# Order of the token rows behind the index weights, the residual's wait and the first attention weights

## The diff under test

The two raw tiles of the attention weights get a place of their own behind the experts' weights, and the first of them are loaded before the barrier that ends the experts' phase instead of behind it. In the index of batch 1, the load of a row tile and its wait for a scatter come one place later in SyncE's order, behind the next index weights, and the wait is for the scatter of the other buffer's earlier tile. VectorE's wait for the residual goes from ahead of head 0 to the first mixing, behind the residue of head 1.

```diff
@@ -269,8 +269,6 @@
 
 
         cursor[0] = REST
-        wh_raw = place("wh_raw", [P, 640])
-        wp_raw = place("wp_raw", [P, KQ, P])
         wh = pair("wh", [P, 640])
         wp = pair("wp", [P, KQ, P])
         HEADS = cursor[0]
@@ -287,6 +285,7 @@
         rinv = place("rinv", [P, NT])
         PT = pair("PT", [P, 3, 512])
         oT = place("oT", [P, 2, 512])
+        ATTENDED = cursor[0]
 
 
         cursor[0] = HEADS
@@ -297,7 +296,7 @@
         xo = place("xo", [P, NT, D])
         g_a = place("g_a", [P, NT, D])
         g_b = place("g_b", [P, NT, D])
-        assert cursor[0] <= nc.sbuf_base + SLAB
+        MIXED = cursor[0]
 
 
         cursor[0] = REST
@@ -312,6 +311,9 @@
         xe = place("xe", [P, 2, D])
         cursor[0] = max(cursor[0], WA)
         we = place("we", [P, NWR, 3 * D])
+        assert max(ATTENDED, MIXED) <= cursor[0]
+        wh_raw = place("wh_raw", [P, 640])
+        wp_raw = place("wp_raw", [P, KQ, P])
         assert cursor[0] <= nc.sbuf_base + SLAB
 
         def projection(c, u, part):
@@ -559,16 +561,31 @@
 
                 for part, there in zip(kept, kept_d):
                     sp.dma_start(plain(there[b]), plain(part)).then_inc(kept_out.sem, kept_out.step)
+
+                def token_rows(hp, u):
+                    sp.dma_start(rows[:, u, :], xn_d[hp * 2 + u]).then_inc(row_in[u].sem, row_in[u].step)
+
+                def next_head(hp, u):
+                    sp.wait_ge(wi_lo_ok.sem, wi_lo_ok.at(b * H + hp * 2 + u))
+                    sp.dma_start(wi_raw[:, u], io["wi"][hp * 2 + u + 2]).then_inc(wi_in[u].sem, wi_in[u].step)
+
                 if b == B - 1:
                     for u in range(2):
-                        sp.dma_start(rows[:, u, :], xn_d[u]).then_inc(row_in[u].sem, row_in[u].step)
-                with sp.Fori(0, PAIRS - 1) as hp:
+                        token_rows(0, u)
+                for u in range(2):
+                    next_head(0, u)
+                if b == B - 1:
+                    sp.wait_ge(row_sc[0].sem, row_sc[0].at(1))
+                    token_rows(1, 0)
+                with sp.Fori(1, PAIRS - 1) as hp:
                     for u in range(2):
-                        sp.wait_ge(wi_lo_ok.sem, wi_lo_ok.at(b * H + hp * 2 + u))
-                        sp.dma_start(wi_raw[:, u], io["wi"][hp * 2 + u + 2]).then_inc(wi_in[u].sem, wi_in[u].step)
+                        next_head(hp, u)
                         if b == B - 1:
-                            sp.wait_ge(row_sc[u].sem, row_sc[u].at(hp * 2 + 1))
-                            sp.dma_start(rows[:, u, :], xn_d[hp * 2 + u + 2]).then_inc(row_in[u].sem, row_in[u].step)
+                            sp.wait_ge(row_sc[1 - u].sem, row_sc[1 - u].at((hp - 1 + u) * 2 + 1))
+                            token_rows(hp + u, 1 - u)
+                if b == B - 1:
+                    sp.wait_ge(row_sc[1].sem, row_sc[1].at((PAIRS - 2) * 2 + 1))
+                    token_rows(PAIRS - 1, 1)
                 sp.wait_ge(kept_out.sem, kept_out.at((b + 1) * len(kept) - 1))
                 if b == B - 1:
 
@@ -588,8 +605,8 @@
                     block_loads(it, j, block_owner(it, j), range(KM), False)
             for j in range(TAIL):
                 block_loads(GROUPS, j, block_owner(GROUPS, j), range(KM), j == TAIL - 1)
+            first_weights()
             barrier(sp, 4)
-            first_weights()
 
             for b in range(B):
 
@@ -1373,7 +1390,6 @@
                 barrier(dve, 5 + 2 * b)
 
 
-                dve.wait_ge(xo_in.sem, xo_in.at(b))
                 for h in range(H):
                     j, n = h % 2, b * H + h
                     dve.wait_ge(ohi_ok.sem, ohi_ok.at(n))
@@ -1381,6 +1397,8 @@
                     if h % 2 and h < H - 1 or h == H - 2:
 
                         t = h // 2 if h % 2 else NT - 1
+                        if t == 0:
+                            dve.wait_ge(xo_in.sem, xo_in.at(b))
                         dve.wait_ge(g_in[t].sem, g_in[t].at(b * 2 + 1))
                         dve.scalar_tensor_tensor(xo[:, t, :], g_a[:, t, :], gates[:, 0, b * NT + t:b * NT + t + 1], xo[:, t, :], ALU.mult, ALU.add).then_inc(mix_ok.sem, mix_ok.step)
                         dve.wait_ge(mix_ok.sem, mix_ok.at((b * NT + t) * 2))
```

## The computation

```python
xn = _layernorm(x, axis=-1)
x = x + attn(xn, ...) + ffn(xn, ...)

# attn: index, selection, attention
qr = _rmsnorm(xn @ q_a_w.T, q_a_ln_w)
iq = rope(qr @ idx_wq_b_w.T)                 # 16 heads of 128
ik = rope(_layernorm(xn @ idx_wk_w.T))
idx_scores = einsum('bqh,bhqk->bqk', iw, relu(einsum('bqhd,bkd->bhqk', iq, ik)))
keep = top_k(idx_scores, 128) & causal
attn = softmax(where(keep, qh @ kh * SCALE, NEG))
out = (attn @ v) @ o_w.T

# ffn: tokens sorted by expert, three products, weighted sum of each token's two rows
h = silu(ragged_dot(x_sorted, w1)) * ragged_dot(x_sorted, w3)
out = sum_k topk_w[k] * ragged_dot(h, w2)[place_of(token, k)]
```

## Where the time went without the edit

| what | us |
|---|---|
| time, median of 2 runs | 3436.51 (3434.6 to 3438.43) |
| the profiled execution: its own time, its span | 3437.88, 3435.8 |
| one index step (head), batch 0: `wi_lo` at 200.37, then at 211.32 | 10.95 |
| `wh_raw` load of one head, median from issue to landing | 2.8 |
| VectorE idle at the first mixing of batch 0, until `g_b` was there | 7.2 |

### Profiler output for the unedited kernel

One profiled execution on the slowest core, in us unless ns is written; L12 is line 12 of the kernel. 1 busy time (PEld: TensorE's weight loads), 2 busy tenths in 40 slices (PEclk: granted clock), 3 DMA queues, 4 the chain that ended last, 5 costly groups with the idle time before them and its releaser, 6 DMA issues.

```text
span 3435.8 us, 59196 instructions
## 1 busy us (share of the span) xinstructions
PE 3117.3 (91%) x18918; PEld 2767.8 (81%) x18918; DVE 2160.2 (63%) x4128; ACT 1676.0 (49%) x3245; POOL 1496.5 (44%) x1129
## 2 busy tenths in 40 slices
PE   5797467789999999999999997999997999999989
PEld 5586456679898989898989996888886778888867
DVE  4697565667676758585858685655564456555644
ACT  3454233455555555555555554555554235555542
POOL 4453344545454545545555543333333433333334
PEclk8898689999999999999999999999999999999999
DMA  5201211276565655656565630000002610000024
GB/s 210 93 18 48 94 46 57 89 259 220 188 214 187 213 194 201 208 194 207 193 215 193 229 140 33 25 27 29 25 29 88 227 48 22 31 25 29 25 89 171
DMA packets 114619, 415.48 MB, mean 121 GB/s; under 512 B 12544, under 2 KB 19712, under 8 KB 112256
## 3 DMA queue, kind: packets, MB, share of 16 engines
q1 hardware_dynamic: 97616, 365.00, 30.7%
q0 software_dynamic: 6848, 29.36, 2.2%
q10 hardware_dynamic: 9968, 18.62, 1.5%
HBM read 346.34 MB, written 66.58 MB: 120 GB/s over the span
## 4 chain that ended last, share of the span: by engine, by line
PE 78%; DVE 7%; issue 6%; DMA 4%; ACT 3%; POOL 1%; SPq 1%; ACTq 0%; DVEq 0%; POOLq 0%
PE banks L473 25%; PE banks L474 24%; PE banks L475 24%; PE banks L1780 3%; DMA wi_raw<-in_wi 1%; DMA xs_d<-rows,slot_now 1%; DVE acc L1185 1%; ACT banks L740 1%; DMA xo<-in_x 1%; POOL iy L1464 1%; PE banks L1670 1%; DVE probs L1323 0%; DVE turned L1172 0%; DVE turned L1173 0%; DVE scaled L1171 0%
## 5 line engine op out<-in xcount | busy, mean ns | idle before, releaser
L1514 POOL TENSOR_TENSOR wdn_lo<-we,wdn_hi 128x512 fp32r<-128x512 f32 x322 | 678.5, 2107 | 682.2 <-ACT wdn_hi L781 682.2
L473 PE MATMUL banks<-xeT_hi,wgu_hi 128*128 (+1 forms) x2576 | 726.3, 282 | 35.6 <-issue 30.9
L475 PE MATMUL banks<-xeT_hi,wgu_lo 128*128 (+1 forms) x2576 | 727.5, 282 | 0.0
L474 PE MATMUL banks<-xeT_lo,wgu_hi 128*128 (+1 forms) x2576 | 727.5, 282 | 0.0
L1526 POOL TENSOR_SCALAR probs<-probs,rinv 128x128 f32<-128x128 f32 (+6 forms) x224 | 349.0, 1565 | 713.7 <-DVE rinv L1329 713.7
L473 PEld LDWEIGHTS banks<-xeT_hi,wgu_hi 128*128 128x128 f32 x2576 | 498.4, 193 | 47.7 <-issue 29.2
L474 PEld LDWEIGHTS banks<-xeT_lo,wgu_hi 128*128 128x128 f32 x2576 | 498.4, 193 | 24.1 <-issue 13.2
L475 PEld LDWEIGHTS banks<-xeT_hi,wgu_lo 128*128 128x128 f32 x2576 | 498.6, 194 | 0.0
L1085 DVE TENSOR_TENSOR wgu_lo<-we,wgu_hi 128x1024 fp32r<-128x1024 f32 x322 | 392.4, 1219 | 6.0 <-ACT wgu_hi L769 5.8
L769 ACT ACTIVATE wgu_hi<-we 128x1024 fp32r<-128x1024 f32 x322 | 338.9, 1053 | 7.5 <-POOLq L468 7.5
L774 ACT ACTIVATE sg<-banks 128x256 f32<-128x256 f32 (+1 forms) x322 | 112.8, 350 | 466.6 <-PE banks L475 465.5
(11 more groups left out here) (265 smaller groups left out, 7719.2 us busy)
## 6 DMA issues: line engine op xcount, KB each, us to landing
we<-in_we SPq DMA_DIRECT2D x322, 768.0 KB, 4.3
oT_d<-oT SPq DMA_DIRECT2D x64, 256.0 KB, 2.0
oT_raw<-oT_d SPq DMA_DIRECT2D x32, 512.0 KB, 3.3
wh_raw<-in_wh SPq DMA_DIRECT2D x32, 320.0 KB, 2.8
xs_d<-zero SPq DMA_DIRECT2D x16, 512.0 KB, 5.4
xe<-xs_d SPq DMA_DIRECT2D x16, 512.0 KB, 6.8
ys_d<-ye ACTq DMA_DIRECT2D x16, 512.0 KB, 4.5
ow_raw<-in_ow SPq DMA_DIRECT2D x32, 256.0 KB, 3.6
```

The lines of the kernel that those rows point to most:

```text
L473: pe.matmul(out, left[0], right[0], start=start, stop=False, skip_group_check=True)
L474: pe.matmul(out, left[0], right[1], start=False, stop=False, skip_group_check=True)
L475: return pe.matmul(out, left[1], right[0], start=False, stop=stop, skip_group_check=True)
L1514: pool.tensor_tensor(wdn[1][:, q, :], we[:, m % NWR, 2 * D:], plain(wdn[0][:, q, :]), ALU.subtract).then_inc(wdnlo_ok.sem, wdnlo_ok.step)
```

## A guess before measuring

The prediction took the chain that sets the end as the bound, mainly batch 1's index stage; 78 + 7 + 2 + 3 = 90 us off it, forecast 3348 us, range 3332 to 3374 us.

## On the chip

Run time went down by 2.5%.

The changed kernel takes 3352.76 us (median of 2 runs, 3350.31 and 3355.2) against 3436.51 us before: ratio 0.9751, 95% interval 0.9727 to 0.9774. That is 84 us less, 78 to 94 by the interval. The profiled execution took 3350.31 us, its span is 3348.2 us. First the page of the changed kernel: busy times, strips, and the shares of the chain that ended last.

What follows compares the result with a forecast made beforehand.

Steps and rivals of the forecast that it cites:

- The main term: Index stage of batch 1: sending index weights ahead of the scatter wait saves 6.0 us in each of 13 steps, 78 us.
- the residual's term: Output projections: moving VectorE's wait for the residual gains 7 us in batch 1 and 2 us in batch 0.
- The scatter on GpSimd: Index stage of batch 1: the scatter's 3.2 us a step nearly fits GpSimd's idle 3.33 us, new step 11.2 us.
- The strongest way to no gain: Batch 1's index: scatter delays GpSimd's next sum, step stays near 16.5 us, kernel near 3436 us; within 2% had 0.12.
- The residual in batch 1: Output projection of batch 1: TensorE can work on two heads during the residual's wait of 8.57 us, gaining 7 us.
- The residual in batch 0: Output projection of batch 0: first mixing waits 7.2 us longer for gathered rows, most wait moves to head 2, gain 2 us.
- The early attention weights: Phase change to attention: loading the first weights early takes one load's landing off, 3 us by the median of 2.8.

## Looking back

### Why the prediction was right, and which step of it was not

Forecast were 3348 us, faster by over 2%; measured are 3352.76, 2.5% faster. The sum was 78 us from the index stage of batch 1, 9 from the residual, 3 from the attention weights. The main term held and explains the outcome; the residual's term was off by 5 to 7 us, and one half of it had the wrong sign. The terms add up to 90 us, which gives 3346.5; the forecast was put at 3348. That the total came so close owes something to luck: the main term was some 3 us too small, the residual's too large.

**The main cause: index weights that stood behind a fresh scatter.** Forecast: each head of batch 1's index waits for a scatter to land (2.75 us) and then for the weights' load (2.60 us), and sending the weights first frees 13 heads of it, 78 us. Measured: with SyncE's order changed alone, the kernel took 3356.28 us against 3438.78, 82.5 us less, and in the changed kernel the stage ends 81.1 us earlier (the first load of sorted rows goes out at 615.0 and no longer at 696.1). That the wait did it, and not the order of the loads, is shown by four row buffers in place of two: order kept, the wait turned to a scatter two steps older (and the loops unrolled), and a head again took 10.87 us instead of 17.2; the kernel took 3350.85 us, 87.9 less. The Trainium skill, DMA: Bandwidth & Descriptors, "Anatomy of one DMA — SWDGE (gpsimd) path", states that a semaphore wait happens on the issuing sequencer before dispatch, and that the DMA engines themselves never wait. On SyncE's queue the trace agrees: in the kernel before a scatter had landed at 506.06, and the next row's load went out at 506.20 and the weights' load at 507.07.

**The scatter on GpSimd.** Forecast: its 3.2 us a head nearly fit into an idle place of 3.33 us, so 11.2 us a head. They fit wholly: 10.87 us, the mean step of batch 0, which has no scatter, with GpSimd still waiting 0.17 to 0.32 us for VectorE behind it. TensorE, busy for 129.46 of the 130.38 us of twelve heads, hardly pauses now. With 10.87 in place of 11.2 the 13 heads come to 82 us, and to 80 if the step before is also taken as its mean, 17.05, in place of the one step of 17.2; measured were 81.1 and 82.5. The strongest way to no gain, that GpSimd would hold the step near 16.5 us, failed at this same place, by a few tenths of a us.

**The residual in batch 1.** Forecast 7 us, as TensorE can work on two heads while it lands. The projection, from the residual's load to the last output store, got shorter by 5.7 us (100.5 to 94.8). TensorE starts 3.9 us after the residual's load goes out and no longer 10.0; what is left is the split of head 0's operands, with GpSimd's half of it the last. VectorE now waits 6.99 us at the first mixing, for the gathered rows `g_b`, but here that ends while TensorE still has heads 0 and 1 to do, and it runs on without a stop.

**The residual in batch 0: the step that failed.** Forecast: most of the wait moves to head 2, but 2 us remain as a gain. Instead the projection, here from the residual's load to the first output store, got longer by 3.6 us (103.7 to 107.3). With the residual's wait moved alone it was 106.7, and with the wait put back in batch 0 only, 104.1, so the loss belongs to this edit. VectorE makes head 2's residue only behind the first mixing, and the mixing now waits 22.90 us for the gathered rows. That these would hold the first mixing was foreseen; two effects of it were not. First, TensorE finishes heads 0 and 1 early and stands for 14.12 us, so its matmuls start again at the lower of its two clock levels, 1.2 GHz: the first eleven of head 2 come 0.43 us apart instead of 0.23, 2.2 us. In the kernel before it had one such start, now it has two. Second, the mixing begins 28.8 us after the residual's load and no longer 26.5, and head 2's first matmul at 32.5 and no longer 31.3 us: 1.2 us. The later mixing came in both profiles with the early start and in none of the four without it (28.8 and 28.7 against 26.5 to 26.6 us). Of the 2.3 us, 0.8 lie in GpSimd's issue: the first gather of `g_b` goes out 7.1 us after the residual's load and no longer 6.3; the rest is its landing, 21.6 us instead of 20.1. The loads of heads 2 and 3, which go out 5 and 10 us after the residual's and no longer 18 and 19.5, are in flight beside the gathers in that time; that they are the cause is only argued: no run moved them alone. The Trainium skill, DMA: Bandwidth & Descriptors, "Rules for kernel authors", advises to issue a DMA early and to wait on its semaphore late. The trace agrees in batch 1, where the late wait gave 5.7 us, and not in batch 0, where it cost 3.0 to 3.6, as another transfer was the true bound. Alone, the residual's edit in both batches took the kernel from 3438.78 to 3435.06 us (ratio 0.9988, interval 0.9979 to 0.9998): a gain of a few us where 9 were forecast.

**The early attention weights.** Forecast 3 us by the median landing of one load. TensorE's wait at the phase change fell from 14.4 to 11.9 us: 2.5 us. The rest of that wait is VectorE's end of the selection (until 1988.3) and the split of the weights behind it, which the change doesn't touch. This part was not run alone; it is far below what the times resolve.

Put together from measured stages: 81 + 5.7 - 3.6 + 2.5 = 86 us, against 84 (78 to 94) in the times and 87.6 between the spans of the two profiled executions.

### What to carry to other kernels

A queue that issues in order passes every wait on to all loads behind it: look in the chain for a transfer that starts right behind an unrelated transfer's landing, and either issue the urgent load first or make the wait ask for something older (82.5 and 87.9 us here). Before counting an engine's new work as a cost, find the idle place it falls into and compare the two lengths; here 3.2 us fitted into 3.33. When a late wait only lets TensorE run ahead to the next wait, the work done early is not time won, and the second restart at the lower clock is paid on top (2.2 us here).

### What was not expected of the hardware

The end of the index stage depends on what else is in flight: the last scatter took 8.25 us to land with seven loads of 768 KB issued 6 to 10 us ahead of it, where scatters in the middle of the stage took 2.7; with those loads sent 27 us earlier (573.18 against 600.14), the sorted rows could be loaded 2.8 us after the last scatter's issue. The kernel with those early loads, the one with four row buffers, was 5.4 us faster than that with the new order alone (3350.85 against 3356.28); that this is the scatter's landing is not shown, as other stages of the two differ by as much. The clock of TensorE in the index stage rose from 0.89 to 1.00 once no head held a gap of several us.
